# Finer input loads, a second transform from pairs of half-precision factors, weight algebra inside the modes stage, scores on packed modes, and spectral products on halves of the array's rows

## What was changed

- The second load of the images comes in eight pieces instead of four, one after every third group up to the 24th, where the four came after groups 4, 7, 10 and 13. The two reductions on TensorE that the statistics need stand later in the first transform.
- The second transform takes each factor as a high and a low fp16 part and does three fp16 products in place of one fp32 product. VectorE makes the low parts, ScalarE evicts the result. VectorE and GpSimd each normalise 8 of the 16 column groups of the rows' images that VectorE did before.
- The weight algebra moves from a stage of its own into VectorE's program of the modes stage, behind the high modes; ScalarE's normalisation of the other 16 groups moves to the scores stage, between its product and the softmax.
- The scores take one packed block of 128 modes and a block of 36 rows in place of four blocks. Probabilities are transposed by VectorE in 32 x 32 squares and stored for 64 rows of two batches each.
- In the mix stage each spectral product of 128 rows and 512 columns becomes two products of 64 rows and 256 columns, on the two halves of the array's rows and into the two banks of a pair; three pairs rotate over single parts of a step.

```diff
--- before.py
+++ after.py
...
+    m.h33H = b[:, 8448:8448 + P * K33].bitcast(F16).rearrange("p (t x) -> p t x", t=P)
+    m.h33L = m.spare[:, 0:P * K33].bitcast(F16).rearrange("p (t x) -> p t x", t=P)
...
+    m.probT = b[:, 8448:9472].rearrange("p (h t) -> p h t", h=HEADS)
+    m.probS = b[:, 9472:9984].rearrange("p (h t) -> p h t", h=HEADS)
+    m.fewX = few[:, 328:400].rearrange("p (s j i) -> p s j i", s=2, j=4)
+    m.lowX = b[:, 256:512].rearrange("p (c m) -> p c m", c=2)
...
-                if g in (3, 6, 9, 12):
-                    q = g // 3 - 1
-                    sp.dma_start(m.a[:, q * Q:q * Q + Q, :], x[:, q * Q:q * Q + Q, :]).then_inc(arrived[q], 16)
+                if g % 3 == 2 and g < 24:
+                    r = slice(g // 3 * R, g // 3 * R + R)
+                    sp.dma_start(m.a[:, r, :], x[:, r, :]).then_inc(arrived[g // 6], 16)
...
+            pool.memset(m.feat, 0.0).then_inc(s.cleared, 1)
+            pool.wait_ge(s.dft, 16)
+            pool.tensor_scalar(m.scaled, m.dft, 128.0, None, ALU.mult).then_inc(s.split, 1)
+            pool.wait_ge(s.split, 1)
+            pool.tensor_copy(m.dftH, m.scaled).then_inc(s.split, 1)
+            pool.wait_ge(s.split, 2)
+            pool.tensor_tensor(m.dftL, m.scaled, m.dftH, ALU.subtract).then_inc(s.split, 1)
...
+            act.wait_ge(s.dft, 16)
+            act.activation(m.col[:, 12:13], m.dft[:, 0:1], ACT.Sqrt)
...
-                    if g == 28:
+                    if g == 31:
                         act.wait_ge(s.added, 1)
                         act.activation(rstd, var, ACT.Sqrt).then_inc(s.rooted, 1)
-                    if g == 30:
-                        act.wait_ge(s.added, 2)
-                        act.activation(m.col[:, 4:5], m.col[:, 3:4], ACT.Sqrt).then_inc(s.rooted, 1)
             act.wait_ge(s.fixed, 1)
             for lo, hi in chunks:
                 for b in range(NB):
                     t = slice(NT * b, NT * b + NT)
-                    e = act.activation(m.half33[:, t, lo:hi], m.half33[:, t, lo:hi], ACT.Copy, scale=m.col[:, 16 + b:17 + b])
+                    e = act.activation(m.h33H[:, t, lo:hi], m.half33[:, t, lo:hi], ACT.Copy,
+                                       scale=m.col[:, 16 + b:17 + b])
                 e.then_inc(s.high, 1)
+            act.wait_ge(s.added, 2)
+            act.activation(m.col[:, 4:5], m.col[:, 3:4], ACT.Sqrt).then_inc(s.rooted, 1)
             for r in range(rounds):
                 act.wait_ge(s.second, r + 1)
+                act.activation(m.ft[:, r * per:r * per + per, :].rearrange("p x y -> p (x y)"),
+                               m.ps[4 + r % 4][:, 0:per * FQ], ACT.Copy, scale=2.0 ** -13).then_inc(s.evicted, 1)
...
+            pe.wait_ge(s.split, 3)
             begins = [lo for lo, _ in chunks]
             for k in range(FQ):
                 r, j = divmod(k, per)
                 if k in begins:
-                    pe.wait_ge(s.high, begins.index(k) + 1)
+                    pe.wait_ge(s.low, begins.index(k) + 1)
                 if j == 0:
                     reached(pe, s.evicted, r - 3)
                 o = m.ps[4 + r % 4][:, j * FQ:j * FQ + FQ]
-                mm = pe.matmul(o, m.half33[:, :, k], m.dft, start=True, stop=True)
+                pe.matmul(o, m.h33H[:, :, k], m.dftH, start=True, stop=False)
+                pe.matmul(o, m.h33H[:, :, k], m.dftL, start=False, stop=False)
+                mm = pe.matmul(o, m.h33L[:, :, k], m.dftH, start=False, stop=True)
...
-            vec.tensor_scalar(m.col[:, 16:20], m.ps[6][:, 0:NB], 1.0, None, ALU.mult)
+            vec.tensor_scalar(m.col[:, 16:20], m.ps[6][:, 0:NB], 64.0, None, ALU.mult)
...
+            for i, (lo, hi) in enumerate(chunks):
+                vec.wait_ge(s.high, i + 1)
+                for b in range(NB):
+                    t = slice(NT * b, NT * b + NT)
+                    e = vec.scalar_tensor_tensor(out=m.h33L[:, t, lo:hi], in0=m.half33[:, t, lo:hi],
+                                                 scalar=m.col[:, 16 + b:17 + b],
+                                                 in1=m.h33H[:, t, lo:hi],
+                                                 op0=ALU.mult, op1=ALU.subtract)
+                e.then_inc(s.low, 1)
+            vec.wait_ge(s.low, len(chunks))
+            for g in range(8):
+                vec.tensor_scalar(m.a[:, :, g * 4:g * 4 + 4], m.a[:, :, g * 4:g * 4 + 4],
+                                  mean[:, g:g + 1], rstd[:, g:g + 1], ALU.subtract, ALU.mult)
...
-    for k, (m0, n) in enumerate(MT):
-        jobs += [(m.modes[:, cpt, m0:m0 + n], n, m.modesT[0:n, k, cpt, :], P, 'modes') for cpt in (0, 1)]
+    jobs += [(m.lowW[:, cpt], P, m.wq[:, 0, cpt, :], 64, 'weights') for cpt in (0, 1)]
+    jobs += [(m.fewW[:, cpt].rearrange("p j i -> p (j i)"), 36, m.wq[0:36, 1, cpt, :], 64, 'weights') for cpt in (0, 1)]
+    jobs += [(m.lowX[:, cpt], P, m.modesT[:, 0, cpt, :], P, 'modes') for cpt in (0, 1)]
+    jobs += [(m.fewX[:, cpt].rearrange("p j i -> p (j i)"), 36, m.modesT[0:36, 1, cpt, :], P, 'modes') for cpt in (0, 1)]
...
+            for cpt, half in ((0, wre), (1, wim)):
+                vec.tensor_copy(m.fewW[:, cpt], over(half[:, 0:9, 0], 1, 4))
+                pick = m.lowW[:, cpt].rearrange("p (a r k) -> p a r k", a=2, r=8)
+                vec.tensor_copy(pick[:, 0], half[:, 0:8, 1:9])
+                vec.tensor_copy(pick[:, 1], half[:, 18:26, 1:9])
...
+            vec.wait_ge(s.copied, len(banks))
+            sk = m.skips
+            n5 = len(MT)
+            c.step(vec.tensor_tensor(w.sum, m.wT[:, :, 0, 0:48], over(sk[:, 0:48], 1, n5), ALU.add))
...
+            c.step(vec.tensor_tensor(m.qk, m.wq[:, :, 0, 0:32], over(sk[:, 0:32], 1, 2), ALU.add))
+            q0, k0, q1, k1 = m.qk[:, :, 0:16], m.qk[:, :, 16:32], m.wq[:, :, 1, 0:16], m.wq[:, :, 1, 16:32]
+            vec.tensor_tensor(m.pq[:, 0], q0, k0, ALU.mult)
+            vec.tensor_tensor(m.pq[:, 1], q1, k1, ALU.mult)
+            vec.tensor_tensor(m.pq[:, 2], q1, k0, ALU.mult)
+            c.step(vec.tensor_tensor(m.pq[:, 3], q0, k1, ALU.mult))
+            vec.tensor_tensor(m.pq[:, 0], m.pq[:, 0], m.pq[:, 1], ALU.add)
+            c.step(vec.tensor_tensor(m.pq[:, 2], m.pq[:, 2], m.pq[:, 3], ALU.subtract))
+            vec.tensor_scalar(m.aA[:, 0, :], m.pq[:, 0, 0], 128.0, None, ALU.mult)
+            vec.tensor_scalar(m.aA[:, 1, :], m.pq[:, 2, 0], 128.0, None, ALU.mult)
+            vec.tensor_scalar(m.aA[:, 2, :], m.pq[:, 2, 0], -128.0, None, ALU.mult)
...
+            for g in range(8, 16):
+                pool.tensor_scalar(m.a[:, :, g * 4:g * 4 + 4], m.a[:, :, g * 4:g * 4 + 4],
+                                   m.norms[1][:, g:g + 1], m.rstd[:, g:g + 1], ALU.subtract, ALU.mult)
...
-def stage_weights(nc, held, m):
-
-    s = semaphores(nc, held, "weights", "v")
-    w = weight_views(m)
-
-    with nc.Block() as block:
-        @block.scalar
-        def _(act):
-            for g in range(16, 32):
-                act.activation(m.a[:, :, g * 4:g * 4 + 4], m.a[:, :, g * 4:g * 4 + 4], ACT.Identity,
-                               bias=m.back[:, g:g + 1], scale=m.rstd[:, g:g + 1])
...
+    left = [(0, 0), (1, 1), (0, 1), (2, 0)]
 
     with nc.Block() as block:
-        def operands(k, j):
-            a, part = left[j]
-            return over(m.modesT[:, k, part, :], 1, HEADS), over(a[:, k, :], 2, P)
+        def operands(j):
+            i, part = left[j]
+            return over(m.modesT[:, 0, part, :], 1, HEADS), over(m.aA[:, i, :], 2, P)
...
+            c.step(vec.transpose(m.probS.rearrange("p h t -> p (h t)"), m.prob.rearrange("p h s -> p (h s)")))
             vec.wait_ge(s.cleared, 2)
             for b in range(NB):
                 q = slice(NT * b, NT * b + NT)
-                ins = vec.tensor_copy(m.probD[q, :, NT * b:NT * b + NT], m.prob[q])
-            ins.then_inc(s.probs, 1)
+                vec.tensor_copy(m.probT[q, :, NT * (b % 2):NT * (b % 2) + NT], m.probS[q])
             c.step(vec.tensor_tensor(m.score, m.prob, over(w.cm, 2, NT), ALU.mult))
             c.step(vec.tensor_reduce(w.mix, m.score.rearrange("p h s -> p s h"), AX.X, ALU.add))
+            c.step(vec.transpose(w.mixT, w.mix))
             for b in range(NB):
                 q = slice(NT * b, NT * b + NT)
-                ins = vec.tensor_copy(m.mixD[q, NT * b:NT * b + NT], w.mix[q])
-            ins.then_inc(s.probs, 1)
-            vec.wait_ge(s.mixed, 1)
-            c.step(vec.tensor_copy(m.mixT, m.ps[5][:, 0:P]))
-
-            vec.scalar_tensor_tensor(out=m.mixA, in0=m.ps[5][:, 0:P], scalar=m.col[:, 0:1], in1=m.ident,
+                ins = vec.tensor_copy(m.mixT[q, NT * b:NT * b + NT], w.mixT[q])
...
+            x, a = operands(2)
+            pool.tensor_tensor(m.prod[:, 2], x, a, ALU.mult).then_inc(ready[2], 1)
+            pool.tensor_tensor(m.few[0:36], over(m.modesT[0:36, 1, 0, :], 1, HEADS), over(m.aS[0:36], 2, P), ALU.mult)\
+                .then_inc(ready[4], 1)
...
```

(129 more changed lines are left out.)

101 lines of the change are left out of this document (44 added, 57 removed).

## What the kernel has to compute

```python
# layer 0, on 128 images (4 batches x 32 tokens) of 128 x 128
x = x + codano(_gn(x))                        # _gn: normalised over groups of 4 columns, in each batch
# codano:
tokens_norm = instance_norm(tokens, norm1_g, norm1_b)
k = fno_layer(tokens_norm, key_w, ...)        # 16 heads, 64 x 64, from 16 x 9 low modes
q = fno_layer(tokens_norm, query_w, ...)
v = fno_layer(tokens_norm, value_w, ...)      # 16 heads, 128 x 128
dprod = softmax(einsum('bhtd,bhsd->bhts', qf, kf) / scale)
attn = einsum('bhts,bhsd->bhtd', dprod, vf)
attn = fno_layer(attn, proj_w, ...)           # heads back to one image
# ... then instance norms and two more fno_layers (mixers), a GELU
# layer 1, on 4 x 16384 tokens of 128 numbers
t = t + attention(_ln_t(t))                   # takes most of the time, is not changed
t = t + mixture_of_experts(_ln_t(t))          # is not changed
# fno_layer: rfft2, product with complex weights on the low modes, irfft2, plus a 1x1 convolution
```

## The kernel as it stood

| what | value |
|---|---|
| median of 3 runs | 2462.3 us (2458.96 to 2466.84) |
| the profiled execution's own time | 2462.15 us |
| its span | 2460.4 us |
| mean granted TensorE clock | 0.901 |
| stretch of the stages that the change touches | 0 to roughly 260 us |
| busy over the span | PE 86%, DVE 79%, ACT 70%, POOL 25% |

### Its profile

One profiled execution on the slowest core, in us unless ns is written; L12 is line 12 of the kernel. 1 busy time (PEld: TensorE's weight loads), 2 busy tenths in 40 slices (PEclk: granted clock), 3 DMA queues, 4 the chain that ended last, 5 costly groups with the idle time before them and its releaser, 6 DMA issues. The chain is left out here.

```text
span 2460.4 us, 30994 instructions
## 1 busy us (share of the span) xinstructions
PE 2118.0 (86%) x10428; PEld 1091.7 (44%) x10428; DVE 1947.8 (79%) x3553; ACT 1723.9 (70%) x2471; POOL 616.5 (25%) x752
## 2 busy tenths in 40 slices
PE   7858573985589999999999999999999999756778
PEld 6823232772244444444444444444444444323332
DVE  4565797768878888888888888898888788667776
ACT  1254515646567888888888888888888888657676
POOL 0024620532540220220120121021000000036678
PEclk9978765555689999999999999999999999879999
DMA  9001436000000000000000000000000000000111
GB/s 296 1 1 69 129 86 146 1 1 1 6 1 1 1 1 1 1 1 1 1 1 1 1 1 1 1 1 1 1 1 1 1 1 1 9 13 22 31 31 44
DMA packets 80258, 55.73 MB, mean 23 GB/s; under 512 B 11220, under 2 KB 78676, under 8 KB 79077
## 3 DMA queue, kind: packets, MB, share of 16 engines
q1 hardware_dynamic: 74900, 52.38, 7.0%
q10 hardware_dynamic: 5200, 1.38, 0.3%
HBM read 36.91 MB, written 16.78 MB: 22 GB/s over the span
## 5 line engine op out<-in xcount | busy, mean ns | idle before, releaser
L1872 ACT ACTIVATE inner<-banks,key_bias,scales 128x1024 f32<-128x1024 f32 x512 | 617.2, 1206 | 211.1 <-PE banks L1745 205.9
L1994 DVE TENSOR_TENSOR weights_low<-weights,weights_high 128x1024 f16<-128x1024 f32 x512 | 675.5, 1319 | 17.0
L1879 ACT ACTIVATE weights<-inner 128x1024 f32<-128x1024 f32 x512 | 541.1, 1057 | 16.0 <-DVE weights_low L1994 0.3
L1990 DVE CAST weights_high<-weights 128x1024 f16<-128x1024 f32 x512 | 371.1, 725 | 180.9 <-ACT weights L1879 168.3
L2068 POOL CAST sums_high<-sums 128x512 f16<-128x512 f32 x32 | 39.4, 1231 | 1089.7 <-ACT sums L1862 1071.8
L1745 PE MATMUL banks<-queries_high,keys_high 128*128 128x512 f16 x1024 | 304.6, 379 | 0.7 <-ACT inner L1872 0.7
L1760 PE MATMUL banks<-weights_high,tokens_high 128*128 128x512 f16 x1024 | 304.6, 379 | 0.0
L1760 PE MATMUL banks<-weights_high,tokens_low 128*128 128x512 f16 x1024 | 304.5, 379 | 0.0
L1745 PE MATMUL banks<-queries_low,keys_high 128*128 128x512 f16 x1024 | 304.5, 379 | 0.0
L1760 PE MATMUL banks<-weights_low,tokens_high 128*128 128x512 f16 x1024 | 304.5, 379 | 0.0
L1745 PE MATMUL banks<-queries_high,keys_low 128*128 128x512 f16 x1024 | 304.5, 379 | 0.0
(11 more groups left out here) (569 smaller groups left out, 3387.3 us busy)
## 6 DMA issues: line engine op xcount, KB each, us to landing
images_b<-in_x SPq DMA_DIRECT2D x32, 256.0 KB, 6.7
images_a<-in_x SPq DMA_DIRECT2D x4, 2048.0 KB, 13.3
mixed_scratch<-images_a SPq DMA_DIRECT2D x4, 2048.0 KB, 6.3
result<-group_result SPq DMA_DIRECT2D x32, 256.0 KB, 2.3
images_b<-mixed_scratch SPq DMA_DIRECT2D x10, 768.0 KB, 5.0
images_a<-in_x SPq DMA_DIRECT2D x10, 768.0 KB, 9.3
mixer_weights<-in_L_conv_mixer_w SPq DMA_DIRECT2D x4, 272.0 KB, 6.3
table<-tables ACTq DMA_DIRECT2D x1, 772.5 KB, 5.9
```

What stands on the lines that cost most here:

```text
L1872: act.activation(m.inner[:, t % 2, :], m.pair[t % 2], ACT.Exp, scale=m.fs[:, 1:2], bias=m.kb[:, c // QN % 2, k:k + 1]).then_inc(s.inner, 1)
L1879: act.activation(m.wt[:, t % 2, :], m.inner[:, t % 2, :], ACT.Exp).then_inc(s.outer, 1)
L1990: vec.tensor_copy(m.wH[:, t % DEEP, :], m.wt[:, t % 2, :]).then_inc(s.high, 1)
L1994: vec.tensor_tensor(m.wL[:, t % DEEP, :], m.wt[:, t % 2, :], m.wH[:, t % DEEP, :], ALU.subtract)\
```

## Expected

The prediction took the change to act on the first 260 us, later stages untouched, and summed stage by stage: gains of 6 + 7 + 9 + 22 + 6 = 50 us, so 2412 us, range 2394 to 2434.

## Timing with the edit

New time over old: 0.9833, so faster.

The changed kernel takes 2421.7 us (2419.14 to 2423.36, 4 runs) against 2462.42 us for the kernel before: a ratio of 0.9833 (95% interval 0.9818 to 0.9849), 41 us less. The forecast was 2412 us, within 2394 to 2434. The stages that change last to 290 us in the kernel before, not to 260 us.

What follows compares the result with a forecast made beforehand.

Steps and rivals of the forecast that it cites:

- Scores: Scores stage, 50 us: two of VectorE's eight products remain, PE transposes and their evictions go; 28 us left, 22 us gained.
- Second transform: Its 66 fp32 products, 32.4 us, become three half-precision passes each, about 21 to 24 us; low parts delay chunks: 7 us gained.
- Modes and weights: Weights' stage of 11.7 us: algebra moves into VectorE's idle time during Gram products, packing adds about 3 us: 9 us gained.
- First transform: Spread-out row loads let TensorE finish about 10 us sooner; a VectorE statistics chain of some 3 us stays: 6 us gained.
- Mix: Mix stage: step falls from 3.43 to about 2.8 us over 16 steps if halves run together, 10 us, else nothing; counted 6.
- The strongest way to the other side: TensorE's clock stays lower through second transform and mix, about 15 and 35 us more; ends near 2472 us; chance of slower 0.02.

## Afterwards

### Why the prediction was right in its total, and wrong in two of its terms

The main cause of the 41 us is work taken off the path in the stages ahead of the mix: the scores stage fell from 50.6 to 28.5 us, the second transform from 35.1 to 20.9 us, modes and weights together from 37.1 to 29.6 us, and the first transform with its statistics from 77.4 to 72.7 us. That is 48.5 us, and the mix stage takes back 7.3 us of it. The shares are read from the stages' lengths in the two traces. The second transform and the mix stage were also put back alone; the scores, the weights and the loads were not.

The total came nearer to the forecast by luck: the second transform brought 7.2 us more than forecast and covered half of the 13.3 us that the mix missed by. Without that the time would have been about 2429 us, still within the range.

- **Scores, 22 us forecast, 22.1 measured.** VectorE's eight products of 3.4 us became two, and the PE transposes of the probabilities and their copies went. Of the 22.1 us, 21.4 lie ahead of the exponential, which came 17.7 us into the stage in place of 39.1; the tail behind it, forecast at 10 us, took 10.8 in place of 11.5, so the transposes brought 0.7. The forecast that ScalarE's 11.4 us of normalisation, now ahead of the exponential, would hold it to about 18 us was right as a bound: ScalarE was ready at 17.6 us, VectorE's scores at 17.7. Two products on VectorE took 5.7 us each, more than the 3.4 us assumed. The 3.4 us was a mean over products of 5.7 us beside GpSimd's and 2.3 us without them. This was hidden: with GpSimd's products on VectorE the sums were ready 3.5 us sooner and the exponential still came at 17.5 us, and that kernel took 2420.9 us in its one run against 2421.7.
- **Second transform, 7 us forecast, 14.2 measured.** The mechanism was right, the size was not. The step that failed is the assumption that an fp16 pass costs a quarter of an fp32 product, 0.12 us. The passes followed one another every 0.061 us, so a column takes 0.184 us in place of 0.487 us. With the fp32 products alone put back the transform took 35.0 us again, and the kernel 2433.7 us, 12 us more. ScalarE's scaling and the low parts on VectorE hold the first half of the transform now: TensorE is busy 12.9 of 20.9 us.
- **Modes and weights, 9 us forecast, 7.5 measured.** The algebra did go into the time in which VectorE waited for the Gram products. VectorE's work ahead of them, the packing in it, took 14.5 us in place of 11.2, about the 3 us more that were expected. The Gram products and their copies took 14.0 us in place of 13.2: TensorE's granted clock was 0.71 in the stage, against 1.00 in the modes stage before. With the second transform's fp32 products put back the clock was 1.00 here too, and the stage took 28.7 us in place of 29.6.
- **First transform, 6 us forecast, 4.7 measured.** TensorE's wait for columns fell by 9.1 us and its products ended 8.3 us sooner, where 10 were forecast; the later row loads pushed the statistics back, so that 5.5 us of their chain stood behind the products, where 3 were forecast and 1.9 stood before.
- **Mix, 6 us gain forecast, 7.3 us loss measured.** The step that failed was that halves which run together would bring the step down from 3.43 us to the other engines' pace of about 2.8 us (6 us was a weighting of 10 if they run together and nothing if not). The 2.8 us were read from no line of the trace; GpSimd's two additions take 2 x 1.29 = 2.6 us a step. The halves do run together: with both on the same 64 rows, a half step took 2.11 us in place of 1.69. But each change between a half-row and a full-row product costs about 0.2 us, and there are four in a step, 0.8 us of the 0.86 us that the halves save. With the two parts put together, two changes a step, the step took 2.97 us. The Trainium skill, in "TensorEngine Tiling (Array Packing)", Key Properties, says that changing the tiling mode drains TensorE; these steps agree, with 0.2 us for each change. So the halves gained next to nothing, 3.38 us a step in place of 3.43. And the forecast had no term for VectorE's 4.47 us reductions, where the 7.3 us are lost. The same edit left one part of a spectral step, 0.6 us, in place of two, 1.7 us, ahead of the spatial product at which TensorE waits behind a reduction: its pause grew from 1.75 to 2.96 us, and the granted clock then fell from 2.4 to 1.2 GHz, for 3 to 7 us. The twelve steps from the first reduction to the fourth took 53.0 us in place of 45.6. With full products put back the mix stage took 89.4 us and the kernel 2412.0 us; with the half products kept and only the reductions split in two, the stage took 86.4 us and the kernel 2411.0 us. Splitting brings more than the loss back, and it was not run with full products.

The strongest way to the other side, the lower clock through the second transform and the whole mix, did not come: the clock was 1.00 in the second transform and 0.82 in the mix. It did come in small, behind the reductions. The 2472 us given for that case was also summed too low: 15 us for the second transform and 35 for the mix on top of 2412 make 2462 us, and with most of the scores' 22 us and slower inverse stages it is more than 2472. What makes the clock fall is not settled: pauses of 1.7 us were harmless in the kernel before, but one of that length was followed by over 40 us at the lower clock where the halves shared their rows, and of three pauses of 2.35 us, with the two parts put together, the first two were followed by the lower clock and the third was not.

### What to carry to other kernels

Alternating half-row with full-row products on TensorE can cost as much as the halves save: group them, and count the changes. Before an order on an engine is made finer, see how far it lets the engine run ahead of the longest instruction of the engine that feeds it; here the halves cost 9.7 us against full products, and with the halves kept, splitting VectorE's 4.47 us reductions gained 10.7 us. A mean in the trace can hide two costs: list the instructions one by one before a mean is put into a sum. Price small fp16 products by their spacing in the trace, not by the recorded length of one.

### What the runs showed of the hardware that was not expected

- A change between half-row and full-row fp32 products costs TensorE about 0.2 us: 1.69 us for half a step with two changes, where the products alone account for 0.43 + 0.85 us; with two changes fewer a step fell from 3.38 to 2.97 us.
- An fp16 pass of 128 x 128 weights and 66 columns is issued every 0.061 us at full clock, one eighth of the fp32 product's 0.487 us, though its record says 246 ns.
- VectorE's fp32 products of two inputs, 128 x 2048, took 5.7 us beside GpSimd's and 2.2 us (6.70 us for three) without them. The 5.7 us are close to GpSimd's own 3.6 plus 2.2, as if one had waited for the other. The two engines' four products took 11.4 us together and 9.0 us on VectorE alone, so sharing the work between them gained nothing. The Trainium skill, in "SBUF — State Buffer", Who interferes with whom, says that a DVE instruction with two SBUF inputs contends with a GpSimd instruction that reads SBUF; these two kernels agree.
- GpSimd needed 2.4 us for a scaling of 128 x 512 beside VectorE's work, where VectorE, with GpSimd idle, needed 0.5 us (3.80 us for eight).
